# A routed attention kernel with its first slots reordered, front banks lent to two products and router steps spread

### Which function is being tuned?

```python
x = x + ffn(cond(x, W1, b1, v, itok), sim, gates, wq, wk, wv, wo)      # x: 64 sequences x 128 tokens x 512, fp32

def cond(x, W1, b1, v, kind):                   # a pooled value per token, by a masked softmax
    score = tanh(x @ W1 + b1) @ v
    mask = prefix, postfix or all-but-self, by the kind of the sequence
    p = softmax(where(mask, score, -1e30))
    return (p @ x) / mask.sum(-1)

def ffn(h, ...):                                # h regrouped; 8 experts
    logits = normalize(h) @ normalize_columns(sim) - sigmoid(gates)
    m = logits > 0, or the two best where none is positive
    r = softmax of relu(logits) over the chosen experts
    q, k, v = sum over e of m[:, e] * (h @ wq[e]),  the same with wk, wv      # 512 -> 128 each
    a = softmax(causal(q @ k.T / sqrt(128))) @ v
    return sum over e of (m * r)[:, e] * (a @ wo[e])                          # 128 -> 512
```

### Which lines change?

The loads are reordered and get a semaphore each; the output weights are loaded in the second slot. TensorE's first work is the transposes of x; the router's columns and the kinds are made inside the first slot. Raw weights have four buffers, weights 0 to 2 are split in the first slot and 3 to 7 in the second, the output weights in the third. Products 10 and 11 go into the two banks of the front stage (`ps_tall`). The router's steps are divided anew among the takings, attention's exponential stands ahead of the splitting of `ao_e`, the active bits are read at the slot's head, and tokens are counted behind two more output products.

```diff
-        WR = 3
+        WR = 4
...
+        tall = [p[:].rearrange("p c s -> p (c s)")[:, 0:D3] for p in ps_tall]
+        narrow = [p[:, 0:D3] for p in ps_qkv]
+        product_banks = narrow * 5 + tall + narrow * 2
+        had_bank = [14, 15] + list(range(8)) + [None, None, 8, 9, 12, 13]
...
-            sp.dma_start(W1_raw[:], W1.rearrange("(c p) a -> p c a", p=P)).then_inc(small_in, 16)
             sp.dma_start(x_sb[:, 0, :, :], x[0:2, :, :].rearrange("t s c -> s t c")).then_inc(x_in[0], 16)
-            sp.dma_start(sim_sb[:], sim.rearrange("(c p) e -> p c e", p=P)).then_inc(small_in, 16)
-            sp.dma_start(b1_sb[:], b1.rearrange("(a o) -> a o", o=1)).then_inc(small_in, 16)
-            sp.dma_start(v_sb[:], v.rearrange("(a o) -> a o", o=1)).then_inc(small_in, 16)
-            sp.dma_start(itok_sb[:], itok.rearrange("(o b) -> o b", o=1).broadcast_to([P, B])).then_inc(small_in, 16)
-            sp.dma_start(sig[:], gates.rearrange("(o e) -> o e", o=1).broadcast_to([P, E])).then_inc(small_in, 16)
+            sp.dma_start(W1_raw[:], W1.rearrange("(c p) a -> p c a", p=P)).then_inc(W1_in, 16)
+            sp.dma_start(b1_sb[:], b1.rearrange("(a o) -> a o", o=1)).then_inc(b1_in, 16)
+            sp.dma_start(v_sb[:], v.rearrange("(a o) -> a o", o=1)).then_inc(v_in, 16)
+            sp.dma_start(itok_sb[:], itok.rearrange("(o b) -> o b", o=1).broadcast_to([P, B])).then_inc(itok_in, 16)
+            sp.dma_start(sim_sb[:], sim.rearrange("(c p) e -> p c e", p=P)).then_inc(sim_in, 16)
+            sp.dma_start(sig[:], gates.rearrange("(o e) -> o e", o=1).broadcast_to([P, E])).then_inc(gates_in, 16)
...
-            for e in range(E):
-                sp.dma_start(wo_raw[:, e, :], wo[e, :, :]).then_inc(wo_in, 16)
...
+                if is_first(Q):
+                    for e in range(E):
+                        sp.dma_start(wo_raw[:, e, :], wo[e, :, :]).then_inc(wo_in, 16)
...
-            pool.wait_ge(sim_ss_copied, 1)
-            pool.tensor_tensor(out=sim_norm[:], in0=sim_norm[:], in1=halves[:], op=ALU.pow).then_inc(sim_norm_ready, 1)
-
-            link(pool.memset(weight16[:], 0.0))
-            link(pool.memset(own_row[:], 0.0))
-            for first in (0, E):
+
+            def first_norms():
+                pool.wait_ge(sim_ss_copied, 1)
+                pool.tensor_tensor(out=sim_norm[:], in0=sim_norm[:], in1=halves[:], op=ALU.pow)\
+                    .then_inc(sim_norm_ready, 1)
...
                 run(x_high, F)
                 run(copy_qk, A_)
-                weights_high(F, Q, 0, 4)
-                run(blocked_positions, F)
+                if is_first(Q):
+                    weight_high(4)
+                if F is not None and not is_first(F):
+                    blocked_positions(F)
                 run(take_first, Q, 0)
+                if is_first(Q):
+                    weight_high(5)
+                if is_first(F):
+                    act.wait_ge(b1_in, 16)
                 run(tanh, F)
+                if is_first(F):
+                    blocked_positions(F)
+                if is_first(Q):
+                    weight_high(6)
+                run(exp_attention, A_)
                 run(weighted_high, O, 0)
-                run(exp_attention, A_)
-                weights_high(F, Q, 4, 6)
                 run(exp_front, F)
+                if is_first(F):
+                    act.wait_ge(gates_in, 16)
+                    act.activation(sig[:], sig[:], ACT.Exp, scale=-1.0).then_inc(gate_exp_ready, 1)
+                    weight_high(0)
                 run(copy_p2, A_)
                 run(weighted_high, O, 1)
                 run(copy_p1, F)
-                weights_high(F, Q, 6, 8)
+                if is_first(F):
+                    weight_high(1)
+                if is_first(Q):
+                    weight_high(7)
                 run(copy_ao, A_)
-                for t in range(2):
-                    run(pooled_high, F, t)
+                run(pooled_high, F, 0)
+                out_weights_high(A_, 0)
+                run(pooled_high, F, 1)
+                out_weights_high(A_, 2)
+                if is_first(F):
+                    weight_high(2)
                 run(take_first, Q, 1)
-                out_weights_high(Q, 0, 8)
+                out_weights_high(A_, 4)
                 run(exp_router, F)
+                if is_first(F):
+                    weight_high(3)
+                out_weights_high(A_, 6)
...
+            def squares_of_columns():
+                dve.wait_ge(sim_in, 16)
+                dve.tensor_tensor(out=sim_sq[:], in0=sim_sb[:], in1=sim_sb[:], op=ALU.mult).then_inc(sim_sq_ready, 1)
+
+            def sums_of_columns():
+                dve.wait_ge(sim_ss_ready, 1)
+                dve.tensor_copy(sim_norm[:], ps_attn[:, 0:E]).then_inc(sim_ss_copied, 1)
...
                 run(x_low, F)
                 if is_first(F):
-                    router_columns()
+                    kinds_of_all()
+                    squares_of_columns()
+                if is_first(Q):
+                    weight_low(3)
                 run(weigh, O, 0, 0)
-                weights_low(F, Q, 0, 2)
                 run(take_expert, Q, 0, 1)
                 run(max_attention, A_)
+                if is_first(Q):
+                    weight_low(4)
                 run(weigh, O, 0, 1)
-                weights_low(F, Q, 2, 3)
                 run(take_expert, Q, 0, 2)
-                weights_low(F, Q, 3, 4)
+                if is_first(Q):
+                    weight_low(5)
                 run(take_expert, Q, 0, 3)
+                if is_first(F):
+                    shares_of_all()
                 run(max_front, F)
+                if is_first(F):
+                    weight_low(0)
+                    sums_of_columns()
                 run(weigh, O, 1, 0)
                 run(attention_weights, A_)
-                weights_low(F, Q, 4, 5)
                 run(take_expert, Q, 0, 4)
+                if is_first(Q):
+                    weight_low(6)
                 run(weighted_low, O, 0)
-                weights_low(F, Q, 5, 6)
                 run(take_expert, Q, 0, 5)
                 run(weigh, O, 1, 1)
-                weights_low(F, Q, 6, 7)
                 run(take_expert, Q, 0, 6)
-                weights_low(F, Q, 7, 8)
+                if is_first(Q):
+                    weight_low(7)
                 run(take_expert, Q, 0, 7)
                 run(weighted_low, O, 1)
                 run(pooled_low, F, 0)
                 run(pooled_low, F, 1)
+                if is_first(F):
+                    router_columns()
+                    weight_low(1)
                 run(take_expert, Q, 1, 1)
-                out_weights_low(Q, 0, 4)
+                out_weights_low(A_, 0)
+                run(add_x, O, 0)
                 route(Router.take_products, Router.join_parts, Router.shares)
                 run(take_expert, Q, 1, 2)
-                run(add_x, O, 0)
-                route(Router.norms, Router.guard_norms, Router.inverse_norms, Router.logit_scales,
-                      Router.scale_logits)
+                out_weights_low(A_, 2)
+                route(Router.norms, Router.guard_norms, Router.inverse_norms)
                 run(take_expert, Q, 1, 3)
-                route(Router.logits, Router.differences, Router.comparisons, Router.gates)
+                route(Router.logit_scales, Router.scale_logits, Router.logits)
                 run(take_expert, Q, 1, 4)
-                route(Router.two_best, Router.set_mask, Router.keep_mask)
+                route(Router.differences, Router.comparisons)
                 run(take_expert, Q, 1, 5)
+                route(Router.gates, Router.two_best, Router.set_mask, Router.keep_mask)
+                run(take_expert, Q, 1, 6)
+                out_weights_low(A_, 4)
                 route(Router.sum_weights, Router.inverse_weights)
-                run(take_expert, Q, 1, 6)
                 run(find_bits, F)
+                if is_first(F):
+                    weight_low(2)
                 run(add_x, O, 1)
                 run(take_expert, Q, 1, 7)
-                out_weights_low(Q, 4, 8)
+                out_weights_low(A_, 6)
...
-            pe.wait_ge(consts_ready, 1)
-            for i in range(2):
-                pe.matmul(ps_qkv[i][:, 0:D3], zeros16[:, 0:P], zeros16[:], start=True, stop=True)
-            pe.wait_ge(sim_sq_ready, 1)
-            for c in range(NC):
-                last = pe.matmul(ps_front[:, 0:E], ones[:], sim_sq[:, c, :], start=(c == 0), stop=(c == NC - 1))
-            last.then_inc(sim_ss_ready, 1)
-            pe.wait_ge(sim_ss_copied, 1)
+            pe.wait_ge(ident_ready, 1)
+
+            def squares_of_columns():
+                pe.wait_ge(sim_sq_ready, 1)
+                for c in range(NC):
+                    last = pe.matmul(ps_attn[:, 0:E], ones[:], sim_sq[:, c, :], start=(c == 0), stop=(c == NC - 1))
+                last.then_inc(sim_ss_ready, 1)
```

(151 more changed lines are left out.)

30 lines of the change are left out of this document (13 added, 17 removed).

### What does the profiler show before the change?

The page is one execution under the profiler, slowest core; times in us unless marked ns, Lnnn a source line. Parts: engine busy times, 40 slices in busy tenths (PEclk is TensorE's granted clock), DMA queues, the critical chain, the costliest instruction groups (busy, mean ns, idle before and its releaser), DMA issues.

```text
span 1336.0 us, 23958 instructions
## 1 busy us (share of the span) xinstructions
PE 1211.3 (91%) x8443; PEld 771.0 (58%) x8443; DVE 753.9 (56%) x2031; ACT 385.8 (29%) x943; POOL 111.9 (8%) x231
## 2 busy tenths in 40 slices
PE   3568999899999999989999999999999999989986
PEld 2335665555566655555656666566666666656653
DVE  4445565556556566565665566546554556565443
ACT  3222332223233223232333332213322223322111
POOL 3000000000000000000000000000000000000000
PEclk9768999998999999989999999999999999989998
DMA  5221011110011111110111111101111101110001
GB/s 159 85 97 34 1 49 48 49 44 29 32 39 47 47 47 47 47 39 20 44 47 47 39 47 47 47 14 41 39 47 47 43 12 47 39 47 31 32 17 48
DMA packets 42113, 59.51 MB, mean 45 GB/s; under 512 B 3680, under 2 KB 16480, under 8 KB 42080
## 3 DMA queue, kind: packets, MB, share of 16 engines
q1 hardware_dynamic: 42080, 59.05, 13.2%
HBM read 42.26 MB, written 16.78 MB: 44 GB/s over the span
## 4 chain that ended last, share of the span: by engine, by line
PE 83%; DVE 9%; issue 4%; ACT 2%; POOL 1%; DMA 0%; SPq 0%; DVEq 0%; POOLq 0%
PE ps_qkv L982 16%; PE ps_qkv L983 15%; PE ps_qkv L984 15%; PE ps_out L1047 8%; PE ps_wide L1047 7%; PE ps_tall L936 4%; PE ps_front L919 3%; DVE qkv L637 2%; PE ps_tall L908 2%; PE ps_wide L1027 2%; PE ps_attn L1014 1%; PE ps_attn L993 1%; DVE ao_e L702 1%; PE ps_attn L1000 1%; PE ps_front L947 1%
## 5 line engine op out<-in xcount | busy, mean ns | idle before, releaser
L637 DVE SCALAR_TENSOR_TENSOR qkv<-ps_qkv,mask_share,qkv 128x384 f32<-128x384 f32 x448 | 275.7, 615 | 352.3 <-PE ps_qkv L985 344.6
L982 PE MATMUL ps_qkv<-w_hi,pool_hl 128*128 128x384 f16 x1288 | 429.7, 334 | 39.4 <-DVE qkv L637 18.9
L983 PE MATMUL ps_qkv<-w_lo,pool_hl 128*128 128x384 f16 x1288 | 430.0, 334 | 0.0
L984 PE MATMUL ps_qkv<-w_hi,pool_hl 128*128 128x384 f16 x1288 | 429.8, 334 | 0.0
L982 PEld LDWEIGHTS ps_qkv<-w_hi,pool_hl 128*128 128x128 f16 x1288 | 127.9, 99 | 130.9 <-issue 59.6
L984 PEld LDWEIGHTS ps_qkv<-w_hi,pool_hl 128*128 128x128 f16 x1288 | 128.5, 100 | 88.6 <-issue 8.6
L983 PEld LDWEIGHTS ps_qkv<-w_lo,pool_hl 128*128 128x128 f16 x1288 | 128.1, 99 | 73.0 <-issue 6.6
L389 POOL TENSOR_TENSOR sq_half<-pool_sq 128x256 f32<-128x256 f32 x64 | 46.3, 724 | 836.8 <-ACT pool_sq L503 836.7
L507 ACT ACTIVATE ao_hi<-ao_e 128x1024 f16<-128x1024 f32 x64 | 67.6, 1057 | 154.3 <-DVE ao_e L702 154.3
L437 ACT ACTIVATE xT_hi<-ps_tall 128x512 f16<-128x512 f32 x64 | 35.0, 595 | 245.6 <-PE ps_tall L908 245.6
L985 PE MATMUL ps_qkv<-zeros 128*128 128x2 f16 x512 | 83.7, 169 | 22.1 <-DVE qkv L637 12.1
(11 more groups left out here) (171 smaller groups left out, 1655.8 us busy)
## 6 DMA issues: line engine op xcount, KB each, us to landing
x_sb<-in_x_dram SPq DMA_DIRECT2D x32, 512.0 KB, 3.6
xo_sb<-in_x_dram SPq DMA_DIRECT2D x32, 512.0 KB, 4.3
out_dram<-xo_sb SPq DMA_DIRECT2D x64, 256.0 KB, 2.0
w_raw<-in_L_ffn_q_proj_dram SPq DMA_DIRECT2D x8, 256.0 KB, 3.7
w_raw<-in_L_ffn_k_proj_dram SPq DMA_DIRECT2D x8, 256.0 KB, 4.2
w_raw<-in_L_ffn_v_proj_dram SPq DMA_DIRECT2D x8, 256.0 KB, 5.1
wo_raw<-in_L_ffn_o_proj_dram SPq DMA_DIRECT2D x8, 256.0 KB, 5.3
W_raw<-in_L_cond_W_dram SPq DMA_DIRECT2D x1, 256.0 KB, 2.8
```

The costliest lines, as they stand in the source:

```text
L637: dve.scalar_tensor_tensor(out=qkv[:, Q.slot, t, :], in0=ps_qkv[i % 2][:, 0:D3], scalar=mask_share[:, Q.slot, t, e:e + 1], in1=qkv[:, Q.sl ...
L982: pe.matmul(psum[:, 0:D3], hi[:, c, :], w_hi[:, e, c, :], start=(c == 0), stop=False)
L983: pe.matmul(psum[:, 0:D3], hi[:, c, :], w_lo[:, e, c, :], start=False, stop=False)
L984: pe.matmul(psum[:, 0:D3], lo[:, c, :], w_hi[:, e, c, :], start=False, stop=(c == NC - 1))
```

### What were the times without the change?

| | |
|---|---|
| median of three runs | 1338.4 us (1337.01 to 1342.64) |
| profiled execution | 1337.88 us, span 1336.0 us |
| TensorE matmul busy | 1211.3 us, 91% of the span, 8443 matmuls |
| VectorE, ScalarE, GpSimd busy | 753.9, 385.8, 111.9 us |
| the three matmuls of expert products | 429.7 + 430.0 + 429.8 us (they overlap in the engine) |
| a load of x (512 KB), issue to landing | 3.6 us |
| granted clock of TensorE over the span | 0.964 |

### What was predicted before the run?

The prediction took TensorE to bound the kernel, busy 1211.3 of 1336.0 us, so only waits and lowered clock could go. It summed 1338.4 - 32 (head) - 15 (steady slots) to about 1291 us, range 1270 to 1314.

### Did it help?

Change in run time: -4.9%.

The changed kernel takes 1273.76 us, the median of four runs (1273.11 to 1276.95), against 1338.97 us (1337.01 to 1342.64) before: a ratio of 0.951, with a 95% interval of 0.9487 to 0.9532. It is 65 us faster, more than the 47 us forecast, and inside the range, near its lower end of 1270. The profiled execution has a span of 1272.2 us, against 1336.0.

What follows compares the result with a forecast made beforehand.

Steps and rivals of the forecast that it cites:

- First transposes 10 us earlier: Head: with x loaded first, its first transposes start near 5 us instead of 15.26 us, minus 10 us.
- Router's columns, plus 2 to 3 us: Head: 3.7 us of VectorE work, hidden before, now stands between pooled split and router's products, plus 2 to 3 us.
- Second slot, minus 23 us: Second slot: four raw buffers and earlier splitting remove most of 17.2 us of low-half waits and part of the clock loss.
- Third slot, plus 2 us for splitting the output weights: Third slot: splitting the output weights, 4.8 us of VectorE work, moves in here and costs plus 2 us.
- First slots together, minus 32 us: The forecast's total for the head, covering first transposes, router's columns, second slot and output-weight splitting: about minus 32 us.
- Steady slots, minus 15 us: Steady slots: about 12 us of TensorE's waits for takings and the exponential go, and 3 us of half-clock time.
- the clock term: Steady slots: 3 us saved of the half-clock time that leaves the mean granted clock at 0.98.
- The causes named for it: Steady slots: two extra banks, shorter router pieces and the earlier exponential should take about 12 us of TensorE's waits.
- The strongest risk: Early bits loading and later token counting expose 1.3 us at each of 32 slots; with third-slot VectorE load, 1340 us.

Runs made afterwards that it cites:

- everything that recurs put back: Changed kernel with old product banks, bits reading, token counting, exponential place and router grouping; new loads and first slots stay: 1309.06 us, 0.9761 of the kernel before.

### Why the prediction came close on the first slots and fell short on the steady ones

The main cause of the 65 us is that TensorE no longer waits for small loads and sums ahead of x, for the order in which VectorE prepares its weights, finds its masks and takes its products, nor for a register read at a bad place; the first slots and the steady ones gave about half each (32.5 us up to the fourth slot, 30.8 us from there to the 32nd). In the first slots 10.9 us came from transposing x before anything else, and most of the rest is VectorE's order: with the low halves of weights 3 to 6 made right ahead of their own takings again, and nothing else touched, the kernel took 1288.4 us instead of 1273.8. In the slots behind them it is above all the early reading of the active bits and the new division of the router's steps (with the first addition of x, which moved with it): put back one by one, they took the steady stretch from 1052.3 to 1069.6 and 1061.3 us, while with everything that recurs put back it was 1083.3 us, as long as before.

- **First transposes 10 us earlier: right.** They started at 4.36 instead of 15.26 us, and the first high half of x that ScalarE makes of them came 10.9 us earlier.
- **Router's columns, plus 2 to 3 us: the size met, most of it by another cause.** That half came only 8.5 us earlier in the second slot, so the first slot grew by 2.4 us. But with the active bits read behind the transposes again it was 1.9 us shorter: most of the growth is the wait for the bits, 1.56 us at the second slot's transposes. The columns themselves cost some 0.5 us; the router's products waited 4.17 us for the last column step, where before they had waited 2.51 us for GpSimd's sum of squares.
- **Second slot, minus 23 us: right.** It became 22.2 us shorter (60.8 to 38.6), and the waits for low halves fell from 17.2 to 3.1 us. TensorE's idle time in it fell by 15.6 us, and the same 199 matmuls were busy for 6.5 us less. The prediction named both the fourth raw buffer and the earlier splitting. The order is shown to be the larger part: before, a product ended, VectorE took it, split the next weight in 1.75 us, and only then the next product could start, about 2.7 us idle each time (3.84 us once, where VectorE had first to wait 1.61 us for ScalarE's high half). Putting that order back for four weights lost 17.1 of the 22.2 us at the third slot's start. The fourth buffer was not tried by itself.
- **Third slot, plus 2 us for splitting the output weights: wrong, small.** It became 1.9 us shorter (37.8 to 35.9). With everything that recurs put back, and the splitting still in this slot, it was 37.7 us, as long as before: the splitting cost TensorE nothing that the trace shows, and the 1.9 us belong to the steady gain.
- **First slots together, minus 32 us: met by luck.** The forecast's own four terms, -10, +2 to 3, -23 and +2, add up to -28 or -29, not -32. The measured -32.5 agrees with a sum that was added up wrong, and the third slot made up the difference; with the terms as they stand the forecast would have been some 1295 us.
- **Steady slots, minus 15 us: mis-sized, they gave 30.8.** The forecast took 12 us of waits and 3 us of half-clock time. Measured were 17.2 us of idle time and 13.6 us of busy time for the same matmuls. Summed over stretches of 1 us, one minus the granted clock gives 18.76 us before and 8.53 us after, so 10.2 us of the 13.6 are the clock; the clock term was too small by a factor of three. The rest would be matmuls that no longer start behind a gap and so overlap the one before them, which was not measured by itself. Of the 13.6 us, 8.7 came back with the bits read late (1021.1 us busy against 1012.4) and none with the old division of the router's steps.
- **The causes named for it: partly wrong.** The two front banks gave nothing: without them the kernel took 1274.0 us. The division of the router's steps, with the first addition of x, gave 9.0 us of the stretch by itself; with the old division the banks did not lower the waits for takings either (27.4 us, against 24.8 before). The exponential gave 4.0 us in the trace and nothing that the times can tell (1275.8 us with it put back).
- **The strongest risk pointed the wrong way.** It said that reading the bits ahead of the transposes, with the tokens counted later, would expose 1.3 us a slot. The early reading saved 0.6 us a slot, the largest steady part, 17.3 us of the steady stretch in the trace; over the whole run, first slots included, some 10 us by the times. The row was there before the change: of the 22.1 us at the closing matmuls 9.2 were named "issue", for which the forecast gave no cause. In the steady stretch these waits were 1.4 us with the bits read early, and 9.8 us with that reading alone put back. The bits are found while the last output and expert products still run: `active_bits` was written at 688.39 us in a slot whose last product's closing matmul began at 691.08 us. Put back behind the transposes it stands behind the wait for the last taking, with little queued work left to cover it, which is argued from the order of the code and not measured by itself. Only in the first slots, where TensorE has little work, did the risk show: the transposes of the second to fourth slot waited 3.7 us in all for the bits, and with the late reading the fourth slot started 2.7 us earlier.

The parts of the steady stretch add up: 17.3 us for the bits, 9.0 for the router's steps, 4.0 for the exponential and -0.2 for the banks are 30.1 of the 31.0 us that the stretch lost with all of them put back. Each is read from one profiled execution, and executions of one kernel differ by 3 to 6 us in the whole time, so that the sum is closer than the parts are known. The counting of tokens was not tried alone.

That idle time costs clock too is seen in the second slot: with the low halves of weights 3 to 6 made late again, TensorE was idle in it for 16.3 us instead of 6.2, and the same 199 matmuls took 39.8 us instead of 32.5, at a granted clock of 0.75 instead of 0.87 from 40 us on. The Trainium skill, TensorE: Matmul & The Clock Gate, part 1, says that "the default state is throttled, and activity releases the throttle"; by that rule, waits taken away give more than their own length, and the second slot agrees, with 7.3 us of busy time beside 10.1 us of idle time. Not every wait did so: in the steady stretch the old division of the router's steps brought 8.9 us more idle time and no more busy time, and one minus the granted clock summed to 8.55 us there, against 8.53.

### What carries over to other kernels?

When a consumer alternates with an engine that also prepares its next operand, move the preparation several steps ahead: here the loop of product, taking, split, product cost some 2.7 us of idle time a turn, and a lower clock beside it, and the order mattered where buffers and loads stayed the same. Read a register that an engine branches on while that engine still has queued work, ahead of the next wait on another engine and not behind it: here that place was worth 0.6 us a slot. When a profile names an idle stretch "issue", as here, look in the code for a register read there. Two more banks gave nothing here, while a finer division of the taking engine's side work did.

### What did the runs show of the hardware that was not expected?

Two of VectorE's small two-input operations took longer where they met GpSimd's selection of a 128x1024 tile. In the second slot of the changed kernel, VectorE's timeline (start us, duration us, instruction):

```profile
64.60 0.66 DVE L824 TENSOR_TENSOR diff<-logit 128x128 f32<-128x128 f32 x1
65.38 1.12 DVE L832 TENSOR_TENSOR beats<-diff,tie 128x128 f32<-128x128 f32 x1
```

GpSimd's timeline at the same time:

```profile
63.98 1.14 POOL L392 TENSOR_SCALAR_AFFINE_SELECT own_row<-own_row 128x1024 f16<-128x1024 f16 x1
65.26 1.09 POOL L394 TENSOR_SCALAR_AFFINE_SELECT own_row<-own_row 128x1024 f16<-128x1024 f16 x1
```

Both operations take 0.29 us in the first slot; here each ended about 0.15 us behind the selection beside it (65.26 against 65.12, 66.50 against 66.35). With the active bits read late, only the first of the two met a selection: it took 0.90 us and ended at 64.93, the selection at 64.79, and the other, started behind it, took 0.29 us. In the kernel before, where they met none, all 32 of each took 0.29 us. The Trainium skill, SBUF — State Buffer, in its section on the terms, calls the port pair that the two engines share exclusive and "held for the full instruction"; the rows agree.

The granted clock of the first 40 us can't be taken from the records. Over 20 to 40 us the profile of the changed kernel shows 1.00, and that of the kernel without front banks, whose order is the same there, 0.74:

```profile
20.00:40.00 20.00, 9.80 (x72) 7.17 (x73) 15.44 (x48) 11.08 (x16) 2.61 (x6) 0.74 0.51 141
```

Yet the eight transposes of the second slot took 1.94 us in both, against 1.07 us in the steady slots: the lower of the two levels, 1.2 GHz, in both. The changed kernel's timeline shows the same 1.94 us at its very first matmuls:

```profile
4.36 1.94 PE L970 MATMUL ps_tall<-ident,x_sb 128*128 128x128 f32 x8 [4.36 <-DMA x_sb<-in_x_dram]
...
31.52 1.94 PE L970 MATMUL ps_tall<-ident,x_sb 128*128 128x128 f32 x8 [1.56 <-DVE active_bits L766]
```

The durations of like matmuls are the surer sign of the level there.
